# A decoder layer on one core: rounding by f16 writes, one exponential in the WKV scan, residual in the rescale, a later fetch of the FFN weights

**Profile.** One profiled execution on the slowest core, in us unless ns is written; L12 is line 12 of the kernel. 1 busy time (PEld: TensorE's weight loads), 2 busy tenths in 40 slices (PEclk: granted clock), 3 DMA queues, 4 the chain that ended last, 5 costly groups with the idle time before them and its releaser, 6 DMA issues.

```text
span 999.0 us, 11153 instructions
## 1 busy us (share of the span) xinstructions
PE 549.3 (55%) x3816; PEld 247.6 (25%) x3816; DVE 641.9 (64%) x1195; ACT 413.2 (41%) x807; POOL 385.3 (39%) x533
## 2 busy tenths in 40 slices
PE   0052455401575666754566666754565656853887
PEld 0010223201132323322222323322222323421333
DVE  6077577488385766499485676499575776498114
ACT  3022677040336855340336764431346774430320
POOL 2023223273344322475344232465253232465131
PEclk9976556555796556977796566976797667877899
DMA  8922687110524863101424953102425863002001
GB/s 229 218 42 53 98 132 116 37 42 19 102 48 74 145 110 64 51 3 48 115 49 80 148 100 64 53 0 70 99 45 88 143 104 55 11 1 64 21 0 43
DMA packets 223353, 74.55 MB, mean 75 GB/s; under 512 B 212544, under 2 KB 213952, under 8 KB 223296
## 3 DMA queue, kind: packets, MB, share of 16 engines
q1 hardware_dynamic: 218512, 65.32, 34.9%
q0 software_dynamic: 2480, 4.33, 2.4%
q10 hardware_dynamic: 2304, 4.20, 1.1%
HBM read 21.51 MB, written 4.19 MB: 26 GB/s over the span
## 4 chain that ended last, share of the span: by engine, by line
DVE 28%; PE 22%; issue 15%; DMA 15%; POOL 12%; ACT 7%; SPq 1%; POOLq 0%; DVEq 0%; ACTq 0%
PE score_bank L826 9%; DVE neg_max L956 8%; PE y_bank L780 6%; DMA arena<-arena 5%; DMA weightT<-wide 3%; DMA rows<-rows 3%; ACT wide L577 3%; POOL wide L435 2%; DVE wide L937 2%; PE score_bank L711 2%; DVE raw_max L929 2%; PE score_bank L839 2%; POOL arena L422 2%; POOL arena L439 2%; POOL arena L444 2%
## 5 line engine op out<-in xcount | busy, mean ns | idle before, releaser
L577 ACT ACTIVATE wide<-score_bank,exp_bias,sc 128x512 f16<-128x512 f32 x256 | 195.7, 783 | 75.6 <-POOL exp_bias L393 72.5
L956 DVE TENSOR_REDUCE neg_max<-score_bank 128x1 f32<-128x512 f32 x256 | 161.4, 681 | 28.1 <-PE score_bank L722 27.1
L393 POOL TENSOR_SCALAR exp_bias<-neg_max,sc 128x1 f32<-128x1 f32 x256 | 68.6, 268 | 180.6 <-DVE neg_max L956 167.9
L711 PE MATMUL score_bank<-ternT,rows 128*128 128x512 f16 x192 | 67.0, 516 | 106.9 <-DMA rows<-rows 83.2
L839 PE MATMUL score_bank<-dT,hT 128*128 128x512 f16 x352 | 85.2, 407 | 47.2 <-DVE o_tile L1172 37.2
L738 PE MATMUL y_bank<-v_pair,weightT 128*128 128x32 f16 x2048 | 74.8, 187 | 65.4 <-DMA weightT<-wide 47.2
L722 PE MATMUL score_bank<-kT,qT 64*128 64x512 f16 x256 | 81.8, 541 | 42.0 <-ACT wide L577 34.8
L826 PE MATMUL score_bank<-x2T,gT 128*128 128x512 f16 x352 | 92.0, 409 | 23.1 <-issue 23.1
L826 PE MATMUL score_bank<-x2T,uT 128*128 128x512 f16 x352 | 88.4, 397 | 17.2 <-DVE o_tile L1163 17.2
L486 POOL TENSOR_TENSOR hT<-o_tile,hT 128x512 f16<-128x512 f32 x44 | 50.7, 1153 | 118.4 <-ACT hT L659 118.4
L780 PE MATMUL y_bank<-ternT,arena 128*128 128x512 f16 x128 | 56.5, 622 | 66.8 <-DMA arena<-arena 66.8
(11 more groups left out here) (127 smaller groups left out, 974.9 us busy)
## 6 DMA issues: line engine op xcount, KB each, us to landing
x_in<-x SPq DMA_DIRECT2D x4, 1024.0 KB, 5.3
arena<-wT SPq DMA_DIRECT2D x4, 1024.0 KB, 11.1
vT<-ctxT SPq DMA_DIRECT2D x4, 1024.0 KB, 5.7
out<-o_tile ACTq DMA_DIRECT2D x16, 256.0 KB, 2.0
weightT<-wide SPq DMA_TRANSPOSE x128, 3.2
gT<-gateT POOLq DMA_DIRECT2D x1, 1408.0 KB, 10.5
uT<-upT POOLq DMA_DIRECT2D x1, 1408.0 KB, 19.2
dT<-downT POOLq DMA_DIRECT2D x1, 1408.0 KB, 31.3
```

The lines of the kernel that those rows point to most:

```text
L393: g.tensor_scalar(exp_bias[:, p % 4, half:half + 1], neg_max[:, p % 4, half:half + 1], sc[:, at:at + 1], LOG_GRID, ALU.mult, ALU.add).then ...
L577: a.activation(w_int[:, g % RING, half * T:(half + 1) * T], score_bank[:, 2 * (p % DEEP) + half, :], ACT.Exp, bias=exp_bias[:, p % 4, half ...
L711: last = te.matmul(score_bank[:, w + t % 2, :], xT[:, t % 2, c, :], ternT[:, w, c, :], start=(c == 0), stop=(c == NC - 1))
L956: v.tensor_reduce(neg_max[:, p % 4, half:half + 1], score_bank[:, 2 * (p % DEEP) + half, :], AX.X, ALU.max, negate=True).then_inc(max_done, 1)
```

**Old kernel.**

| | before |
|---|---|
| median of 3 runs | 1001.16 us (996.05 to 1002.43) |
| the profiled execution | 1000.85 us |
| span of the profile | 999.0 us |
| PE busy | 549.3 us (55%) |
| DVE busy | 641.9 us (64%) |
| ACT busy | 413.2 us (41%) |
| POOL busy | 385.3 us (39%) |
| granted TensorE clock, mean | 0.728 |

**Computes.**

```python
def act_quant(x):   # last axis; weights are rounded to -1, 0, 1 times their mean size
    scale = 127.0 / jnp.clip(jnp.max(jnp.abs(x), axis=-1, keepdims=True), EPS)
    return jnp.clip(jnp.round(x * scale), -128.0, 127.0) / scale

# 1. attention, 16 heads of 32
xq = act_quant(x)
q = act_quant(heads(bit_linear(xq, Wq)))          # the same for k and v
w = act_quant(softmax(q @ k.T / sqrt(32)))
y = act_quant(w @ v)
y = act_quant(bit_linear(y, Wp))

# 2. WKV, k = x, v = ctx; a scan over the 512 steps, per channel (stated without its shift by a maximum)
y_t = (p + exp(u + k_t) * v_t) / (q + exp(u + k_t))
p, q = exp(w) * p + exp(k_t) * v_t, exp(w) * q + exp(k_t)

# 3. FFN, 1408 wide
out = (silu(x @ gate.T * gate_s) * (x @ up.T * up_s)) @ down.T * down_s
```

**Patch.** Values are scaled by 127 * 2^-24 / max instead of 127 / max and written as f16: the f16 grid is 2^-24 there, so the write rounds. ACT's shift, POOL's two passes that took the shift away from x and q, and their semaphores are gone: ACT writes x and the two copies of q, DVE writes q, k and v already rounded. In the scan phase one exponential, exp(k - u/2), serves both places; the current step's term gets its factor exp(u) in a scalar_tensor_tensor on DVE. The residual x is added by the DVE instruction that scales z back, no longer by POOL. The FFN weights' fetch moves from the program's start to the start of batch 0's scan phase, and SyncE issues the first two x transposes ahead of the fourth weight.

```diff
-            turn_x(0, 0)                     # SyncE; was after all loads
             for m in range(NW):
                 if m >= 3:
+                    turn_x(0, 0)
+                    turn_x(0, 1)
                     sp.wait_ge(weight_ternary, m - 2)
...
-            pool.wait_ge(w_loaded[V], 16)    # POOL, at its start
-            for (src, dst), loaded in zip(ffn_weights, ffn_loaded):
-                g.dma_start(dst[:], src).then_inc(loaded, 16)
             def wkv(b):
+                if b == 0:
+                    for (src, dst), loaded in zip(ffn_weights, ffn_loaded):
+                        g.dma_start(dst[:], src).then_inc(loaded, 16)
                 pool.wait_ge(ctx_loaded, (b + 1) * 16)
                 for c in range(NC):
-                    weigh_past(b, c)
-                for c in range(NC):
-                    weigh_now(b, c)
+                    weigh(b, c)
...
-                g.tensor_scalar(x_int[:, t % 2, :], x_shift[:, t % 2, :], -ROUND, 1.0, ALU.add, ALU.mult)     # POOL round_x
-                g.tensor_scalar(q_int..., scaled[:, t % 2, 0:C]..., -ROUND, 1.0, ALU.add, ALU.mult)           # POOL quantise_qkv
-                g.tensor_tensor(x1_rows[:, t, :], x1_rows[:, t, :], x_in[:, t, :], ALU.add)                   # POOL add_x
-                a.activation(x_shift[:, t % 2, :], x_in[:, t, :], ACT.Identity, scale=xs[:, t:t + 1], bias=round_bias[:])
+                a.activation(x_grid[:, t % 2, :], x_in[:, t, :], ACT.Copy, scale=xs[:, t:t + 1])
-                a.activation(scaled[:, t % 2, :], scaled[:, t % 2, :], ACT.Identity, bias=round_bias[:])      # ACT shift_qkv
+                a.copy(q_pair[:, t % 2], grid[:, t % 2, 0:C]...)                                              # ACT split_qkv
...
-                dve.wait_ge(qkv_shifted, n + 1)          # DVE quantise_qkv
+                dve.wait_ge(scaled_done, n + 1)
-                v.scalar_tensor_tensor(out=kv_val, in0=scaled[:, t % 2, C:], scalar=-ROUND, in1=kv_step..., op0=ALU.add, op1=ALU.mult)
+                v.tensor_tensor(kv_val, grid[:, t % 2, C:], kv_step..., ALU.mult)
-                    v.tensor_scalar(x1_rows[:, t, :], z_shift, -ROUND, z_deq[:], ALU.add, ALU.mult).then_inc(z_val_ready, 1)
+                    v.scalar_tensor_tensor(out=x1_rows[:, t, :], in0=z_grid, scalar=z_deq[:], in1=x_in[:, t, :],
+                                           op0=ALU.mult, op1=ALU.add).then_inc(x1_sum_ready, 1)
...
-                    a.activation(e_past[:, c, :], score_bank[:, c, :], ACT.Exp, bias=bon_past[:, c:c + 1])    # ACT wkv
-                    a.activation(e_now[:, c, :], score_bank[:, c, :], ACT.Exp, bias=bon_now[:, c:c + 1])
+                    a.activation(e_all[:, c, :], score_bank[:, c, :], ACT.Exp, bias=e_shift[:, c:c + 1])
-                v.tensor_tensor(scan_q[:, c, 0:T - 1], scan_q[:, c, 0:T - 1], e_now[:, c, 1:], ALU.add)       # DVE denominator
+                v.scalar_tensor_tensor(out=scan_q[:, c, 0:T - 1], in0=e_all[:, c, 1:], scalar=now_gain[:, c:c + 1],
+                                       in1=scan_q[:, c, 0:T - 1], op0=ALU.mult, op1=ALU.add)
-                v.tensor_tensor(ev_now[:, c, 1:], ev_past[:, c, 0:T - 1], ev_now[:, c, 1:], ALU.add)          # DVE numerator
+                v.scalar_tensor_tensor(out=ev_all[:, c, 1:], in0=ev_all[:, c, 1:], scalar=now_gain[:, c:c + 1],
+                                       in1=scan_p[:, c, 0:T - 1], op0=ALU.mult, op1=ALU.add)
```

More of the change, by code:

```diff
@@ L28 @@
 EPS = 1e-5
-ROUND = 1.5 * 2.0 ** 23
+U_RANGE = 80.0
 GRID = 2.0 ** -24
@@ L88, in decoder_layer @@
         exp_dec = sb("exp_dec", [P, NC])
-        bon_past = sb("bon_past", [P, NC])
-        bon_now = sb("bon_now", [P, NC])
+        e_shift = sb("e_shift", [P, NC])
+        now_gain = sb("now_gain", [P, NC])
         xm = sb("xm", [P, NT])
@@ L102, in decoder_layer @@
         rows = sb("rows", [P, 4, C])
-        x_shift = rows[:, 0:2, :]
-        x_int = rows[:, 2, :].bitcast(F16).rearrange("p (s c) -> p s c", s=2)
+        x_grid = rows[:, 2, :].bitcast(F16).rearrange("p (s c) -> p s c", s=2)
         xT = rows[:, 3, :].bitcast(F16).rearrange("p (s k q) -> p s k q", s=2, q=P)
@@ L111, in decoder_layer @@
         wide = sb("wide", [P, 6, C])
-        scaled = wide[:].rearrange("p (s w) c -> p s (w c)", s=2)
+        grid = wide[:, 0:3, :].bitcast(F16).rearrange("p w c -> p (w c)").rearrange("p (s c) -> p s c", s=2)
         w_int = wide[:, 0:4, :].bitcast(F16)
         kv_val = arena[:, 10:12, :].rearrange("p k c -> p (k c)")
-        q_int = arena[:, 8:10, :].bitcast(F16)
+        q_pair = arena[:, 8:10, :].bitcast(F16).rearrange("p s (h i d) -> p s h i d", i=2, d=HD)
         k_pair = sb("k_pair", [P, 2, H, 2, HD], F16)
@@ L131, in decoder_layer @@
         z_step = sb("z_step", [P, 2])
-        y_norm, z_shift = (arena[:, i, :] for i in range(2))
-        y_grid = arena[:, 2, 0:C // 2].bitcast(F16)
+        y_norm = arena[:, 0, :]
+        y_grid, z_grid = (arena[:, 2, :].bitcast(F16)[:, i * C:(i + 1) * C] for i in range(2))
         y_pair = arena[:, 3, :].bitcast(F16)
@@ L138, in decoder_layer @@
                                           for name, n in (("stats", 6), ("mean_var", 2), ("var_eps", 1), ("rstd", 1)))
-        e_past, e_now, ev_now = (arena[:, NC * i:NC * (i + 1), :] for i in range(3))
-        ev_past = wide[:, 0:NC, :]
+        e_all, ev_all = (arena[:, NC * i:NC * (i + 1), :] for i in range(2))
+        scan_p = wide[:, 0:NC, :]
         scan_q = rows
         vT = sb("vT", [P, NC, T])
-        x2_pair = q_int
+        x2_pair = arena[:, 8:10, :].bitcast(F16)
         x2T = sb("x2T", [P, 2 * NC, T], F16)
@@ L196, in decoder_layer @@
         z_quant_ready = sem("z_quant_ready")
-        z_shifted = sem("z_shifted")
-        z_val_ready = sem("z_val_ready")
+        z_rounded = sem("z_rounded")
         x1_sum_ready = sem("x1_sum_ready")
@@ L203, in decoder_layer @@
         x1T_done = sem("x1T_done")
[L204 to L207, removed]
+        e_ready = sem("e_ready")
+        ev_ready = sem("ev_ready")
+        u_ready = sem("u_ready")
+        gain_ready = sem("gain_ready")
         denominator_ready = sem("denominator_ready")
@@ L263, in turn_x @@
                     sp.wait_ge(qkv_done, n - 1)
-                sp.dma_start_transpose(xT[:, t % 2], x_int[:, t % 2, :]).then_inc(xT_in[t % 2], 16)
+                sp.dma_start_transpose(xT[:, t % 2], x_grid[:, t % 2, :]).then_inc(xT_in[t % 2], 16)
             def turn_qk(b, t):
@@ L308, in _ @@
             sp.dma_start(vT[:], cd[:, 0:NC, :]).then_inc(ctx_loaded, 16)
-            turn_x(0, 0)
             for b in range(B):
-                turn_x(b, 1)
+                if b:
+                    turn_x(b, 1)
                 turn_x(b, 2)
@@ L371, in attention_inputs, with kv_low @@
                     if step < NT:
-                        quantise_qkv(b, step)
+                        kv_low(b, step)
                 ffn_slice(b - 1, INPUT_SLICES - 1)
-            def quantise_qkv(b, t):
+            def kv_low(b, t):
                 n = b * NT + t
[L377 to L382, removed]
                 pool.wait_ge(kv_high_ready, n + 1)
@@ L431, in root, with weigh @@
                                 ALU.pow).then_inc(rstd_ready[which], 1)
[L433 to L439, removed]
+            def weigh(b, c):
+                pool.wait_ge(e_ready, b * NC + c + 1)
+                g.tensor_tensor(ev_all[:, c, :], e_all[:, c, :], vT[:, c, :], ALU.mult).then_inc(ev_ready, 1)
             def check_denominator(b, c):
                 pool.wait_ge(first_reciprocal, b * NC + c + 1)
-                pool.wait_ge(ev_now_ready, b * NC + c + 1)
-                g.tensor_tensor(e_now[:, c, 1:], scan_q[:, c, 0:T - 1], e_past[:, c, 1:],
+                g.tensor_tensor(scan_q[:, c, 0:T - 1], scan_q[:, c, 0:T - 1], e_all[:, c, 1:],
                                 ALU.mult).then_inc(reciprocal_checked, 1)
@@ L529, in _, with round_x @@
             act.wait_ge(constants, 1)
-            def shift_x(b, t):
+            def round_x(b, t):
                 n = b * NT + t
@@ L535, in shift_x, with split_qkv @@
                 if n >= 2:
[L536 to L540, removed]
+                    act.wait_ge(xT_in[t % 2], landed(n - 2))
+                a.activation(x_grid[:, t % 2, :], x_in[:, t, :], ACT.Copy, scale=xs[:, t:t + 1]).then_inc(x_rounded, 1)
+            def split_qkv(b, t):
                 n = b * NT + t
                 act.wait_ge(scaled_done, n + 1)
-                a.activation(scaled[:, t % 2, :], scaled[:, t % 2, :], ACT.Identity,
-                             bias=round_bias[:]).then_inc(qkv_shifted, 1)
+                if n >= 2:
+                    act.wait_ge(qT_in[t % 2], landed(n - 2))
+                a.copy(q_pair[:, t % 2], grid[:, t % 2, 0:C].rearrange("p (h d) -> p h d", d=HD).unsqueeze(2).to_broadcast([P, H, 2, HD])).then_inc(
+                    q_ready, 1)
                 act.wait_ge(kv_val_ready, n + 1)
```

(71 more changed lines are left out.)

44 lines of the change are left out of this document (4 added, 40 removed).

**Forecast.** The prediction took the kernel as latency-bound, its end set by handovers between engines and DMA queues. Its terms, 21 + 23 + 12 + 2 = 58 us, led from 1001 to about 943 us, range 920 to 968.

**After the run.** New time over old: 0.933, so faster.

| | before | after |
|---|---|---|
| median of 4 runs | 999.06 us (996.05 to 1002.43) | 932.36 us (929.62 to 934.53) |
| ratio | | 0.933 (95% interval 0.9287 to 0.9374) |
| span of the profile | 999.0 us | 927.8 us |
| DVE busy | 641.9 us (64%) | 627.0 us (68%) |
| ACT busy | 413.2 us (41%) | 392.5 us (42%) |

A forecast was written before the change was run, and what follows sets the result against it.

The forecast's parts named there:

- Start: Before PE's first projection: weight fetch and issue order no longer delay the first transposed x tile, ternary rounding remains; 21 us saved.
- Inputs: Between tile maxima: DVE's wait for ACT's shift and two POOL passes go; 8 us first batch, 5 us each other, 23 us.
- Scan phase: DVE's gapless scan sequence: with four POOL multiplications instead of eight, about half the slow additions and some scans speed up; 12 us.
- Residual: End of the attention: one POOL pass of 1.3 us leaves, covered by PE's FFN slices except in the first batch; 2 us.
- The rival: First scan phase: weights' fetch delays next x load and transposes, outweighing all gains; about 1015 us, slower by over 1%: 0.03.

**Why the prediction was right in sum, and where it was off.**

The prediction gave 943 us, with a range of 920 to 968 us, and the median is 932.36 us: a gain of 66.7 us where the sum had 58. Three of its four terms came out larger than forecast and the fourth with the other sign, so some of the errors cancel in the sum. The main cause of the gain is that three waits or slowdowns left the path that sets the end, each shown by putting its cause back:

- the first x tile's transpose no longer waits behind loads and the fetch of the FFN weights: 23.7 us (956.05 us with the fetch back at the program's start and the transposes back behind the loads);
- x tile 1 of batches 1 to 3 no longer waits for POOL to reconfigure after its reduction over the partitions: 13.2 us (945.59 us with tile 1's transpose held behind a tiny POOL tensor_scalar there);
- POOL multiplies four times, not eight, in each scan phase, and DVE's instructions beside it are no longer slowed: 12.0 us (944.35 us with four multiplications added whose results nobody uses).

By the medians these add up to 48.9 of 66.7 us. The remaining 17.8 us were not isolated by a run, and their cause stays open. The traces offer DVE's wait for ACT's shift, 1.28 us at each of 16 tiles before and gone after, 20.5 us in all; not all of it can have shortened the path, as some tiles now wait for PE instead (1.25 to 2.01 us in batch 0).

By term:

- **Start, forecast 21 us.** Right in mechanism and nearly in size: 23.9 us in the traces. The ternary rounding was taken as the next bound, at about 25 us, and the first projection does start at 23.93 us, right behind it. The prediction named both the fetch and the issue order as what changes, and neither does it alone: the first projection starts 6.4 us later with the fetch put back, 4.0 us later with the order put back, and 24.0 us later with both.
- **Inputs, forecast 23 us: the term that was mis-sized, with 33.1 us measured.** The prediction spread 2 us evenly over the tiles of batch 0 and took 5 us for each later batch, from DVE's 1.27 us wait and from POOL passes that slow DVE's small operations. Batch 0 gave 6.3 us where it had 8, and the later three 26.8 us where it had 15. The step that failed is that all tiles of a batch are alike. The second tile of each later batch (tile 1) stood behind POOL's reconfiguration: from the first tile's maximum to the second's took 14.3, 13.8 and 13.7 us before and 7.0, 7.0 and 8.4 us after. Holding that tile's transpose behind a POOL tensor_scalar brought 13.6, 14.3 and 14.3 us back. The chain of waits named it ("issue" of 7.15 us between the reduction and the x rounding), but the prediction drew its price from the later tiles only. The relief for DVE's small operations came in batch 0 only. From a tile's maximum to its scaling (raw_max to wide in the timelines), the four tiles took 15.6 us before and 12.3 us after there; in batches 1 to 3 it was 43.8 us before and 48.0 us after, and what slows them there stays open. One of them (L932 before, L894 after), in the third tile of the fourth batch, is slow in both timelines, first before, then after:

```profile
730.47 1.02 DVE L932 TENSOR_SCALAR real_max<-real_max 128x48 f32<-128x48 f32 x1
```

```profile
666.06 1.02 DVE L894 TENSOR_SCALAR real_max<-real_max 128x48 f32<-128x48 f32 x1
```

- **Scan phase, forecast 12 us (3 us a batch).** The mechanism is the one forecast, POOL's multiplications slowing DVE's two-input instructions beside them, as the added multiplications showed with 12.0 us. In full the phase gave 3.7 us in batch 0 (32.0 to 28.3 us) and 4.2 us in each other batch, 16.2 us in all before rounding.
- **Residual, forecast 2 us: mis-sized.** POOL's pass of 1.27 us did leave the chain in batch 0: from the issue of the attention's last transpose to the first scan took 14.6 us before and 13.5 us after. But the pairs of heads ahead of it took as much longer, and from the first attention maximum to the first scan it was 107.4 us before and 107.5 us after. In batch 2 that stretch even grew from 110.8 to 112.6 us, and over the four batches by 2.1 us. Why it grew stays open.
- **The rival, the fetch in the first scan phase holding up the next x load and the transposes: it didn't come.** The fetch's last weight lands 25.0 us after its issue (31.3 us before), and the x load beside it takes twice as long, 11.0 us where it took 5.4 us; but it lands at 185.27 us, and DVE first reads it at 202.08 us, so it had 16.8 us to spare. The kernel after, its DMA issues from 165 to 235 us (KB each, us from issue to landing):

```profile
dT<-downT POOLq DMA_DIRECT2D x1, 1408.0 KB, 25.0
x_in<-x SPq DMA_DIRECT2D x1, 1024.0 KB, 11.0
```

DVE waits for x only once in the whole span, 6.1 us at the start, and the stretch from the turn of batch 0's WKV result to batch 1's first tile is 22.8 us after and 22.7 us before.

**What to carry to other kernels.**

When a queue has a reduction over partitions and then an ordinary tensor instruction, look at what that second instruction feeds. If someone waits for it, move it to another engine, as the change did with the x rounding; here its 7 us cost 13.2 us over three batches. The gap in front of the reduction is still there: in batches 1 to 3 DVE waits 18.6 us for the reduction's result before the change and 18.8 us after; what the path would gain without that wait was not run. Two causes of one delay can compound, so put back both, not only each alone, before the price is given to either (the first projection came 6.4 and 4.0 us later alone, 24.0 us together). And count what a second engine's instructions do to DVE's two-input instructions beside them before counting its own time: here POOL had time to spare, and its spare work made DVE's path longer.

**What the runs showed of the hardware that was not expected.**

- POOL stands idle on both sides of a reduction over the partitions, in batches 1 to 3: 5.9 to 6.3 us in front of it, and 6.8 to 7.3 us in front of the next tensor_scalar in the kernel before (10.7 us in batch 0), for a 512-wide tile as for one value per partition (7.2 and 6.8 us in the fourth batch). A MODIFY_POOL_CONFIG of its sequencer stands in each of these gaps, and a memset that ran ahead of the second one started 0.26 us after the reduction's start; from this the gaps are read as reconfiguration. The Trainium skill, "GPSIMD Engine Reference", section 2.1 "Instruction dispatch", puts the load of a fresh kernel's code at about 6 us with no visible instruction in the profile. The trace agrees in front of the reduction, and shows such a gap on the way back too.
- From issue to landing, the first 128 by 512 f16 DMA transpose of an x tile took 2.5 us in the kernel after, 8.8 us behind other loads, 12.8 us beside the FFN fetch, and 27.4 us with both.
